# A state-space language tower on Trainium2: dt in four copies in DRAM, read 16 partitions at a time in chunks of four steps

## Chip, cores and metric

The kernel runs on the 8 cores of one Trainium2 chip (trn2). Each core takes 8 of the 64 sequences, by itself; the cores exchange nothing. The metric is the time of one execution on the device in microseconds (us), that of the slowest core.

## The reference, cut to what matters

```python
e = emb_table[x]; h = einsum('bse,de->bsd', e, proj_w)          # 64 sequences x 256 tokens, D = 256
# attention's place is taken by a selective state-space layer, on _layernorm(h):
xz = einsum('bsd,ed->bse', xn, W_in); x_main, z = split(xz, 2)
x_conv = silu(causal_conv4(x_main) + conv_b)
A = -exp(A_log)                                                  # 64 values
dt = softplus(einsum('bsd,ed->bse', x_conv, W_dt) + b_dt)        # (b, s, 256)
Bm, Cm = x_conv @ W_B.T, x_conv @ W_C.T                          # (b, s, 64)
def step(h, inp):                                                # h: (b, 256, 64)
    A_bar = exp(A * dt_t[..., None])
    h = A_bar * h + xc_t[..., None] * B_t[:, None, :]
    y_t = einsum('bdn,bn->bd', h, C_t) + xc_t * Dp
y = scan(step) * silu(z); out1 = y @ W_out.T + residual
# then a feed-forward layer of 1024 hidden units with gelu and two low-rank products per sequence
```

The recurrence runs over the 256 tokens of a sequence one after the other. Its decay, exp(A * dt), differs for each token, channel (256) and state (64).

## The kernel before, in words

**Layout of the scan.** A core's 8 sequences stand as G = 4 groups of NB = 2. The 128 partitions are the NB = 2 sequences of a group times the N = 64 states: partitions 0 to 63 belong to sequence b = 0 and 64 to 127 to b = 1. In the free dimension lie the 4 groups with D = 256 channels each, 1024 values, in two halves (HALVES) of two groups. The state ring HR holds H_RING = 4 steps of it.

**One step of the scan (T = 0 to 255).** ScalarE makes the decay in place, AR <- exp(ACOL * AR), 128x1024 (line 885). VectorE and GpSimd multiply it with the state of the step before: GpSimd the first 256 columns (line 668), VectorE the other 768 in two instructions (line 1109). TensorE forms x times B of the step in PSUM (scan_u, line 1361; from the tiles RM and LS, whose rows come from DRAM). VectorE adds it, in two halves, giving HR (line 1117). TensorE multiplies HR with C into Y (scan_y, line 1378). ScalarE works AHEAD = 2 steps ahead.

**Where the decay's input comes from.** dt(token, channel) has to stand in all 64 partitions of its sequence. It is made for a tile of TU = 32 tokens of 8 sequences (UNITS = 8 tiles; 128 partitions are 8 sequences x Q = 16 tokens, twice), in the tile PK (line 1024). SyncE (SP) writes it to DRAM, to the tensor rows_dt (`dts` in the code), of two slots, for even and odd tiles (write_dt, line 412). load_dt (lines 431 to 445) reads it back: a chunk is CHUNK = 2 steps of all four groups, and it is loaded with two DMAs, one for each b, each into 64 partitions. The source has a broadcast dimension of 64, so each partition gets the same four runs (one a group) of 2 steps x 256 channels x 4 bytes = 2 KB. AR has CHUNKS = 6 slots of one chunk, 12 steps. A chunk is loaded into its slot when VectorE and GpSimd have used the last step of the chunk that was there (lines 439 and 440), and ScalarE waits for it once a chunk (line 884).

**What else SP's queue does.** Its order is written out by hand. For each step t of a tile SP issues, as the tables SP_LATE and SP_NEXT say: load_dt, if t is a chunk's first step; at t = 16, 18 and 20 the writes of the three bf16 parts (hi, mid, lo) of x and B to rows_x and rows_b (lines 400 and 404); at t = 19 the write of dt; at t = 22 and, for the other half of the tile, at t = 1 of the next, load_rows (line 427), which reads rows of x and B into RM and LS. These are eight DMAs a half tile, each into NPROD = 9 partitions, RM's with runs of 8 KB and LS's with runs of 4 KB. The outputs are stored from ScalarE's queue (line 863). The rest of a tile's work (projections and convolution of the next tile, steps LATE and EARLY; feed-forward of the one before, steps BACK) is put between the steps of the scan on each engine by the slot tables at lines 79 to 108.

**Who waits for the write of dt.** SP, before the first chunk of a tile (line 436), and VectorE, before it overwrites PK for the next tile (line 1023). Both wait for the count of a completed DMA, 16.

Of the kernel before, what the change touches and what calls it, by code (L numbers as in the profile page):

```python
# [5 lines left out]
F32 = mybir.dt.float32  # L6
# [5 lines left out]
BATCH, SEQ, D, N, E, H = 64, 256, 256, 64, 64, 1024  # L12

G, NB = 4, 2
# [4 lines left out]
T2, Q = 2, 16  # L19
# [22 lines left out]


H_RING = 4
CHUNK, CHUNKS = 2, 6
AHEAD = 2
POOL_COLS = 256
LORA_ROWS = 4 * S
# [67 lines left out]
def build(nc, idx, table, proj, win, wdtb, wc2, wout, w1, w2, lng, lnb, convw, convb, alog,  # L116
          dp, bdt, b1, b2, scale, ident, own, half, maskq, xs, bs, dts, out):
    ctx = ExitStack()
    with ctx:
        def sb(name, shape, dt=F32):  # L120
            return ctx.enter_context(nc.sbuf_tensor(name, shape, dt))

        def sem(name):
            return ctx.enter_context(nc.semaphore(name))
# [46 lines left out]
        PKX, PKDT = (PK[:, c:c + XW].rearrange("p (h d) -> p h d", h=T2) for c in (0, XB))  # L171
# [13 lines left out]
        AR = sb("AR", [128, CHUNKS, G, CHUNK, D])  # L185
# [46 lines left out]
        dt_written = [sem(f"dt_written_{par}") for par in ("even", "odd")]  # L232
        dt_loaded = [sem(f"dt_loaded_{slot}") for slot in range(CHUNKS)]
# [51 lines left out]
        def decay(T, g=slice(0, G)):  # L285

            return AR[:, T // CHUNK % CHUNKS, g, T % CHUNK, :]
# [45 lines left out]
        def late(engine, me, n, first=False):  # L333
            return Front(engine, me, n, first)
# [48 lines left out]
        def _(sp):  # L383
# [25 lines left out]
            def write_dt(n, first=False):  # L409

                late(sp, None, n, first).after("dve", "dt")
                sp.dma_start(dts[n % 2].rearrange("h p d -> p h d"), PKDT).then_inc(dt_written[n % 2], 16)

            def load_rows(h):

# [15 lines left out]
            def load_dt(c):  # L431

                n, local = divmod(c * CHUNK, TU)
                h, q = divmod(local, Q)
                if local == 0:
                    sp.wait_ge(dt_written[n % 2], (n // 2 + 1) * 16)
                if c >= CHUNKS:
                    T = (c - CHUNKS + 1) * CHUNK - 1
                    sp.wait_ge(v_done, HALVES * (T + 1))
                    sp.wait_ge(v_pool_done, T)  # L440
                src = dts[n % 2, h].rearrange("(g b q) d -> b g (q d)", b=NB, q=Q)
                for b in range(NB):
                    x = src[b][:, q * D:(q + CHUNK) * D].unsqueeze(0).broadcast_to([N, G, CHUNK * D])
                    sp.dma_start(AR[N * b:N * (b + 1), c % CHUNKS].rearrange("p g t d -> p g (t d)"), x
                                 ).then_inc(dt_loaded[c % CHUNKS], 16)

            def lora_rows():

# [2 lines left out]
                for i in range(4):  # L451
# [4 lines left out]
                    for r in range(4):  # L456
                        row = LORA_ROWS * r + S * i
                        sp.dma_start(E2[row:row + S, i * N:(i + 1) * N],
                                     HNP[q:q + Q * (S - 1) + 1:Q, h, r, :]).then_inc(lora_rows_loaded, 16)

            steps = {name: write_part(name) for name in parts} | {"dt": write_dt, "rows0": load_rows(0)}
            LATE = by_slot(SP_LATE, steps)
            NEXT = by_slot(SP_NEXT, {"rows1": load_rows(1)})
# [3 lines left out]
            for c in range(CHUNKS):  # L467
                load_dt(c)
            for m in range(UNITS):
                for t in range(TU):  # L470
                    c = (m * TU + t) // CHUNK + CHUNKS - 1
                    if t % CHUNK == 0 and m + t and c < SEQ // CHUNK:
                        load_dt(c)
                    if m:
                        for step in NEXT.get(t, []):
                            step(m)
                    if m + 1 < UNITS:
                        for step in LATE.get(t, []):
                            step(m + 1)
                    if m == 1 and t == LORA_SLOT:  # L480
                        lora_rows()
# [237 lines left out]
        def _(act):  # L719
# [158 lines left out]
            def scan_step(T):  # L878

                if T >= SEQ:  # L880
                    return
                if T % CHUNK == 0 or T == 1:
                    c = T // CHUNK
                    act.wait_ge(dt_loaded[c % CHUNKS], (c // CHUNKS + 1) * (16 * NB))
                f(decay(T), decay(T), ACT.Exp, scale=ACOL[:, 0:1]).then_inc(a_ready, 1)  # L885

            for t in range(TU):
# [14 lines left out]
            for T in range(1, AHEAD):  # L902
                scan_step(T)
            for m in range(UNITS):
                for t in range(TU):
                    scan_step(m * TU + t + AHEAD)
                    if m:
                        for step in BACK.get(t, []):
                            step(m - 1)
                    if m == UNITS - 1:  # L910
                        for step in HALF_STEPS.get(t, []):
                            step(m)
                    if m + 1 < UNITS:
                        run(LATE, m + 1, t)
                    if m + 2 < UNITS:
                        run(EARLY, m + 2, t)
# [13 lines left out]
        def _(dve):  # L930
# [87 lines left out]
            def dt_post(n, first=False):  # L1018

                c = late(dve, "dve", n, first)  # L1020
                c.after("pool", "cl")
                if not first:
                    dve.wait_ge(dt_written[(n - 1) % 2], ((n - 1) // 2 + 1) * 16)
                c.done(stt(PKDT, DTX[:], 0.0, DW, ALU.max, ALU.add))

            def y_add(v):
# [474 lines left out]
```

## Time and profile before

| | us |
|---|---|
| median of 2 runs | 995.5 |
| the two runs | 989.22, 1001.78 |
| the profiled execution | 995.46 |
| its span, slowest core (7) | 993.0 |
| spans of the 8 cores | 970.9 to 993.0 |

The profile shows one execution on its slowest core. Engines: PE = TensorE (PEld its weight loads), DVE = VectorE, ACT = ScalarE, POOL = GpSimd, SP = SyncE; a q behind a name is the engine's queue, which issues DMAs. A group "line engine op out<-in xcount | busy, mean ns | idle before <-releaser" puts like instructions together; the idle time is that of the engine just before them. "DMA share" is the time of the core's 16 DMA engines in transfers over the stretch times 16; it can come out a little above 1 where transfers overlap. A DMA's issue ends on the queue before its data land.

### The profile page before, as it was taken

What the parts mean: (1) busy time and instruction counts of PE and PEld (TensorE: products, weight loads), DVE (VectorE), ACT (ScalarE), POOL (GpSimd) and SP (SyncE); (2) the same over time, 40 slices, a digit from 0 to 9 for tenths busy, and PEclk for the clock granted to TensorE, in tenths of its full rate; (3) what the DMA queues carried; (4) which work ended last, traced back from release to release, by engine and by line L of the source; (5) the groups of instructions that cost most, each with busy time, mean ns of one, the idle gap of its engine ahead of it and who ended that gap; (6) DMA issues with size and microseconds to landing.
All of it is one profiled execution on the core that took longest, in us unless ns stands there. A gap on an engine that the chain in (4) does not pass through costs nothing. (4 is left out here: it accounts for less than half of the span.)

```text
span 993.0 us, 13755 instructions; the slowest of 8 cores (970.9 to 993.0 us)
## 1 busy us (share of the span) xinstructions
PE 714.1 (72%) x4532; PEld 340.2 (34%) x4532; DVE 733.2 (74%) x1323; ACT 468.6 (47%) x578; POOL 343.7 (35%) x457
## 2 busy tenths in 40 slices
PE   1612656278596789867995788868896797766898
PEld 1401311034233344423342343434343343321456
DVE  1132898668687798958896879877997779696871
ACT  1502572145462466535751665544763476143531
POOL 4121262224432345322732254332633243242220
PEclk9755765565577778876777778875777677865899
DMA  5189999999699998899999999999999999899700
GB/s 150 36 135 197 210 157 139 158 213 197 151 143 153 224 209 181 184 218 201 211 143 175 204 213 196 155 217 185 218 178 183 214 208 202 152 208 222 169 12 11
DMA packets 118825, 172.11 MB, mean 173 GB/s; under 512 B 27649, under 2 KB 49122, under 8 KB 117346
## 3 DMA queue, kind: packets, MB, share of 16 engines
q1 hardware_dynamic: 116370, 166.51, 86.6%
q10 hardware_dynamic: 1872, 4.20, 1.5%
q0 software_dynamic: 512, 0.53, 0.3%
q8 instruction: 36, 0.59, 0.3%
q14 instruction: 35, 0.29, 0.1%
HBM read 152.79 MB, written 18.35 MB: 172 GB/s over the span
## 5 line engine op out<-in xcount | busy, mean ns | idle before, releaser
L885 ACT ACTIVATE AR<-AR,ACOL 128x1024 f32<-128x1024 f32 x255 | 284.4, 1144 | 348.4 <-DMA AR<-rows_dt 348.1
L668 POOL TENSOR_TENSOR V<-AR,HR 128x256 f32<-128x256 f32 x255 | 192.7, 756 | 483.8 <-DVE HR L1117 265.0
L1109 DVE TENSOR_TENSOR V<-AR,HR 128x256 f32<-128x256 f32 x510 | 323.2, 672 | 25.6 <-ACT AR L885 25.6
L1117 DVE TENSOR_TENSOR HR<-V,UA 128x512 f32<-128x512 f32 x256 | 163.2, 676 | 72.2 <-PE UA L1361 63.9
L1378 PE MATMUL Y<-HR,CS 128*32 128x256 f32 x2048 | 213.0, 498 | 0.3 <-issue 0.3
L1117 DVE TENSOR_TENSOR HR<-V,UB 128x512 f32<-128x512 f32 x256 | 163.1, 676 | 32.1 <-PE UB L1361 19.8
L1361 PE MATMUL UA<-RM,LS 18*128 18x256 bf16 x512 | 67.3, 335 | 112.0 <-DMA LS<-rows_b 70.8
L1361 PE MATMUL UB<-RM,LS 18*128 18x256 bf16 x512 | 66.4, 330 | 57.6 <-DVE HR L1117 57.3
L1361 PEld LDWEIGHTS UA<-RM,LS 18*128 18x128 bf16 x512 | 17.5, 99 | 164.2 <-DMA LS<-rows_b 63.3
L1378 PEld LDWEIGHTS Y<-HR,CS 128*32 128x32 f32 x2048 | 45.4, 122 | 81.7 <-issue 70.2
L1332 PE MATMUL BA<-W,HH 128*128 128x256 f32 x240 | 68.9, 425 | 0.0
L1206 PE MATMUL FB<-XNT,WIN 128*128 128x256 f32 x64 | 30.0, 620 | 36.9 <-ACT XNT L738 35.6
L1361 PEld LDWEIGHTS UB<-RM,LS 18*128 18x128 bf16 x512 | 17.6, 99 | 109.2 <-DVE HR L1117 89.0
L1332 PEld LDWEIGHTS BA<-W,HH 128*128 128x128 f32 x240 | 45.8, 206 | 23.7 <-issue 17.7
L1307 PE MATMUL BA<-YT,W 128*128 128x256 f32 x112 | 42.1, 511 | 7.3 <-DMA E<-YM 7.3
L1215 PE MATMUL FB<-WDTB,XCT 128*128 128x256 f32 x64 | 32.3, 657 | 13.7 <-ACT XCT L768 13.7
L1007 DVE SCALAR_TENSOR_TENSOR CV<-XM,CONVW,CV 128x256 f32<-128x256 f32 x48 | 23.8, 536 | 23.0 <-ACT CV L759 22.9
L1307 PE MATMUL FB<-YT,W 128*128 128x256 f32 x112 | 40.2, 492 | 0.0
L1206 PEld LDWEIGHTS FB<-XNT,WIN 128*128 128x128 f32 x64 | 18.0, 310 | 51.4 <-ACT XNT L738 41.4
L851 ACT ACTIVATE HH<-BA,B1C 128x256 f32<-128x256 f32 x28 | 13.2, 470 | 43.6 <-PE BA L1308 43.6
L1307 PEld LDWEIGHTS BA<-YT,W 128*128 128x128 f32 x112 | 24.4, 242 | 25.1 <-issue 19.6
L1307 PEld LDWEIGHTS FB<-YT,W 128*128 128x128 f32 x112 | 23.5, 233 | 17.7 <-issue 9.8
(149 smaller groups left out, 844.4 us busy)
## 6 DMA issues: line engine op xcount, KB each, us to landing
AR<-rows_dt SPq DMA_DIRECT2D x256, 512.0 KB, 17.4
RM<-rows_x SPq DMA_DIRECT2D x64, 144.0 KB
LS<-rows_b SPq DMA_DIRECT2D x64, 72.0 KB
rows_x<-HI SPq DMA_DIRECT2D x16, 192.0 KB, 8.4
rows_x<-MID SPq DMA_DIRECT2D x16, 192.0 KB, 8.5
rows_x<-LO SPq DMA_DIRECT2D x16, 192.0 KB, 9.5
W<-in_w ACTq DMA_DIRECT2D x2, 1024.0 KB, 8.9
rows_dt<-PK SPq DMA_DIRECT2D x8, 256.0 KB, 8.0
```

The lines of the kernel that those rows point to most:

```text
L668: tt(V[:, 0, cols], decay(T, 0), HR[:, (t - 1) % H_RING, 0, cols], ALU.mult).then_inc(v_pool_done, 1)
L851: c.done(f(HH[:, k, toks(v)], hidden_bank(v, k)[:, toks(v)], func, bias=B1C[:, k:k + 1]))
L885: f(decay(T), decay(T), ACT.Exp, scale=ACOL[:, 0:1]).then_inc(a_ready, 1)
L1007: last = stt(CV[part % 2][:, k], XM[:, k, :, at:at + TU], CONVW[:, k, at:at + 1], CV[1 - part % 2][:, k], ALU.mult, ALU.add)
L1109: tt(by_g(V[:, e, cols]), decay(T, g), by_g(HR[:, (t - 1) % H_RING, e, cols]), ALU.mult).then_inc(v_done, 1)
L1117: tt(HR[:, t % H_RING, e], V[:, e], U[T % 2][e][:, :], ALU.add).then_inc(h_done, 1)
L1206: last = mm(FB[:, part * TOK:(part + 1) * TOK], WIN[:, k, part * 128:(part + 1) * 128], XNT[:, k, :], start=(k == 0), stop=(k == K2 - 1))
L1215: last = mm(dst[:, place * width:(place + 1) * width], lhs[:, k, h * 128:(h + 1) * 128], rhs[:, k], start=(k == 0), stop=(stop and k == K2 ...
L1307: mm(dst, W1[:, k, col:col + 128], tile(v).HNT[:, k, toks(v)], start=(k == 0), stop=False)
L1332: mm(dst, HH[:, k, h * 128:(h + 1) * 128], W2[:, k, :], start=(k == 0), stop=False)
L1361: last = mm(U[T % 2][e][:, g * D:(g + 1) * D], LS[rows, g, t % Q, :], RM[rows, g, t % Q, :], start=True, stop=True, tile_position=(row, 0))
L1378: last = mm(Y[32 * g:32 * g + 32, h * D:(h + 1) * D], CS[:, t // QT % 2, t % QT, g, :], HR[:, t % H_RING, g // PH, g % PH * D:(g % PH + 1) ...
```

## The change

A new constant COPIES = 4. The tensor rows_dt gets a dimension of four copies, and write_dt writes dt four times, one DMA a copy. CHUNK goes from 2 to 4 and CHUNKS from 6 to 3, so AR keeps its size of 12 steps. load_dt loads a chunk with 8 DMAs in place of 2: for each copy and each b one DMA into 16 partitions, N * b + 16 * copy and the 15 behind it, from that copy, with runs of 4 KB. The counts of the waits follow: 64 for a write of dt, 128 for a loaded chunk.

```diff
 H_RING = 4
-CHUNK, CHUNKS = 2, 6
+CHUNK, CHUNKS = 4, 3
+COPIES = 4
...
             def write_dt(n, first=False):
 
                 late(sp, None, n, first).after("dve", "dt")
-                sp.dma_start(dts[n % 2].rearrange("h p d -> p h d"), PKDT).then_inc(dt_written[n % 2], 16)
+                for copy in range(COPIES):
+                    sp.dma_start(dts[n % 2, copy].rearrange("h p d -> p h d"), PKDT).then_inc(dt_written[n % 2], 16)
...
                 if local == 0:
-                    sp.wait_ge(dt_written[n % 2], (n // 2 + 1) * 16)
+                    sp.wait_ge(dt_written[n % 2], (n // 2 + 1) * (16 * COPIES))
                 if c >= CHUNKS:
                     T = (c - CHUNKS + 1) * CHUNK - 1
                     sp.wait_ge(v_done, HALVES * (T + 1))
                     sp.wait_ge(v_pool_done, T)
-                src = dts[n % 2, h].rearrange("(g b q) d -> b g (q d)", b=NB, q=Q)
-                for b in range(NB):
-                    x = src[b][:, q * D:(q + CHUNK) * D].unsqueeze(0).broadcast_to([N, G, CHUNK * D])
-                    sp.dma_start(AR[N * b:N * (b + 1), c % CHUNKS].rearrange("p g t d -> p g (t d)"), x
-                                 ).then_inc(dt_loaded[c % CHUNKS], 16)
+                for copy in range(COPIES):
+                    src = dts[n % 2, copy, h].rearrange("(g b q) d -> b g (q d)", b=NB, q=Q)
+                    for b in range(NB):
+                        x = src[b][:, q * D:(q + CHUNK) * D].unsqueeze(0).broadcast_to([N // COPIES, G, CHUNK * D])
+                        first_row = N * b + N // COPIES * copy
+                        sp.dma_start(AR[first_row:first_row + N // COPIES, c % CHUNKS].rearrange("p g t d -> p g (t d)"),
+                                     x).then_inc(dt_loaded[c % CHUNKS], 16)
...
-                    act.wait_ge(dt_loaded[c % CHUNKS], (c // CHUNKS + 1) * (16 * NB))
+                    act.wait_ge(dt_loaded[c % CHUNKS], (c // CHUNKS + 1) * (16 * NB * COPIES))
...
-                    dve.wait_ge(dt_written[(n - 1) % 2], ((n - 1) // 2 + 1) * 16)
+                    dve.wait_ge(dt_written[(n - 1) % 2], ((n - 1) // 2 + 1) * (16 * COPIES))
...
-    args.append(nc.dram_tensor("rows_dt", (2, T2, 128, D), F32, kind="Internal").ap())
+    args.append(nc.dram_tensor("rows_dt", (2, COPIES, T2, 128, D), F32, kind="Internal").ap())
```

## Rows read from the trace of the kernel before

**Rows 1.** The page: its head, busy time, DMA in 40 slices, the queues.
```profile
span 993.0 us, 13755 instructions; the slowest of 8 cores (970.9 to 993.0 us)
PE 714.1 (72%) x4532; PEld 340.2 (34%) x4532; DVE 733.2 (74%) x1323; ACT 468.6 (47%) x578; POOL 343.7 (35%) x457
...
DMA  5189999999699998899999999999999999899700
...
DMA packets 118825, 172.11 MB, mean 173 GB/s; under 512 B 27649, under 2 KB 49122, under 8 KB 117346
...
q1 hardware_dynamic: 116370, 166.51, 86.6%
```
**Rows 2.** Waits of all engines: who waited for whom, us, times, longest.
```profile
ACT AR L885 <- DMA AR<-rows_dt: 348.1, 77, 32.6
...
PE UA L1361 <- DMA LS<-rows_b: 70.8, 8, 16.9
```
**Rows 3.** DMA issues: the page's list, and lines 444 and 412 by themselves.
```profile
AR<-rows_dt SPq DMA_DIRECT2D x256, 512.0 KB, 17.4
...
rows_dt<-PK SPq DMA_DIRECT2D x8, 256.0 KB, 8.0
...
L444 SPq DMA_DIRECT2D AR<-rows_dt x256: 573/1812/7227, 62.8 to 928.9; - x128
...
L412 SPq DMA_DIRECT2D rows_dt<-PK x8: 359/772/1110, 52.0 to 832.3; - x8
```
**Rows 4.** Busy time by stretch: the scan, and the time of its loads.
```profile
core 7: us, PE busy (x) PEld busy (x) DVE busy (x) ACT busy (x) POOL busy (x), PEclk, DMA share, GB/s
88.00:960.00 872.00, 658.10 (x4264) 300.92 (x4265) 710.77 (x1265) 442.69 (x529) 321.75 (x424) 0.71 0.95 185
62.80:940.00 877.20, 640.99 (x4134) 292.20 (x4134) 692.58 (x1234) 432.37 (x520) 315.43 (x416) 0.71 0.97 188
```
**Rows 5.** The same view of four stretches of different loads.
```profile
23.00:24.00 1.00, 0.00 (x0) 0.00 (x0) 0.00 (x0) 1.00 (x2) 0.19 (x1) 1.00 1.08 410
...
58.50:65.50 7.00, 1.12 (x4) 0.72 (x4) 2.10 (x5) 0.00 (x0) 0.00 (x0) 0.50 0.61 83
429.00:444.00 15.00, 12.64 (x91) 5.38 (x88) 11.71 (x20) 6.64 (x9) 5.46 (x8) 0.65 1.06 223
444.40:446.00 1.60, 1.60 (x17) 0.84 (x15) 0.00 (x0) 1.60 (x3) 0.27 (x1) 1.00 1.04 334
```
**Rows 6.** DMA queues from 429 to 444 us: packets, MB, share of 16 engines.
```profile
DMA packets 1729, 3.35 MB, mean 223 GB/s; under 512 B 98, under 2 KB 98, under 8 KB 1728
...
q1 hardware_dynamic: 1728, 3.34, 106.2%
```
**Rows 7.** DMA queues from 444.4 to 446 us; q10 is ScalarE's.
```profile
q1 hardware_dynamic: 148, 0.28, 53.8%
q10 hardware_dynamic: 133, 0.26, 50.0%
```
**Rows 8.** DMA queue of ScalarE from 25.2 to 25.8 us.
```profile
q10 hardware_dynamic: 202, 0.11, 59.1%
```
**Rows 9.** Issues of line 427, the loads of rows: ns min/median/max.
```profile
L427 SPq DMA_DIRECT2D RM<-rows_x x64: 298/430/2514, 55.5 to 874.5; - x64
L427 SPq DMA_DIRECT2D LS<-rows_b x64: 413/432/2374, 55.8 to 875.0; - x64
```
**Rows 10.** The chain that ended last: start us, us, what; its first steps.
```profile
925.80 0.73 DVE HR L1117 x2
...
928.19 0.73 DVE HR L1117 x2
...
930.57 0.73 DVE HR L1117 x2
```
**Rows 11.** Waits of SP's own queue.
```profile
SPq L444 <- DVE V L1109: 119.0, 72, 6.4
SPq L440 <- POOL V L668: 66.8, 23, 5.2
```

## The prediction, made before the changed kernel was timed

> **What bounds the kernel now.** I read the page first, then the waits, then the DMA by stretches. On the page the DMA engines are busy for eight tenths or more of every slice but one from the third to the thirty-seventh, and one queue, SP's, holds 86.6% of all their time; VectorE, the busiest engine, has 74% [rows 1]. The list of waits says who pays: ScalarE's exponential of the decay (line 885) waits 348.1 us, in 77 pieces, for the loads of dt, and TensorE's first product waits 70.8 us for a load of rows behind them [rows 2]. The rest of the scan's idle time follows from these two. The loads of dt are 256 DMAs of 512 KB, 134.2 MB of the program's 172.1 MB, each landing 17.4 us (median) after its issue [rows 1, 3]. From the first of them (62.8 us) to the last landing (about 940) the DMA engines are busy 97% of the time, at 188 GB/s [rows 4]. So the bound is the transport of dt. Were it free, VectorE's own 710.8 us between 88 and 960 us would be next [rows 4], in a time of 88 + 711 + 33 = 832 us at the least.
>
> The next question is why the DMA engines, always busy, move so little. Four stretches tell it [rows 5]:
> - The store-free stretch from 429 to 444 us holds almost only loads of dt: 223 GB/s, share 1.06, which is 13.1 GB/s for each busy engine (3.34 MB over 1.062 x 16 engines x 15 us) [rows 5, 6].
> - From 23 to 24 us a weight of 128 partitions comes in: 410 GB/s, 24 a busy engine.
> - From 58.5 to 65.5 us the loads of rows are nearly alone, each into nine partitions with nine engines: 83 GB/s, 9.2 for each of the nine.
> - From 444.4 to 446 us the 256 KB store of an output passes between the loads of dt and takes half of the engines' time; the rest of it moves 0.28 MB of dt in a share of 53.8%, 20.3 GB/s a busy engine, against 13.1 without the store [rows 6, 7].
>
> The first three put the rate in the order of the partitions that a DMA writes: 128, 64, 9. A load of dt writes 64. The fourth says that the loads of dt slow each other down: with half of them out of the way, those left are over half as fast again.
>
> Two things could be shared there: the place read (all 16 engines read the same 2 KB at once) or the place written. One row speaks on it. The bias row B2B is loaded into 128 partitions from one single 1 KB row, so all its readers share a place; from 25.2 to 25.8 us, mostly filled by it, its queue moves 0.11 MB in a share of 59.1% of 0.6 us, 19 GB/s a busy engine, in pieces half as long as those of dt [rows 8]. A common source doesn't hold it to 13. And the loads of rows, whose partitions read different rows, are the slowest of all. So I take the written side to be the limit, and the number of partitions of one DMA to be what counts.
>
> **The change, part by part.**
>
> *The shape of the loads.* Bytes stay: 64 chunks of 2 MB in place of 128 of 1 MB. A chunk is now 8 DMAs, of 16 partitions, four runs of 4 KB each: each engine serves one partition of a DMA in place of four. Issue order is copy by copy, so the 16 engines all write partitions 0 to 15, then 64 to 79, then 16 to 31, and so on. No row of before has a load of 16 partitions. The bounds come from both sides. Slow end: a straight line between the 83 GB/s of nine partitions and the 223 of 64 gives 83 + 7/55 x 140 = 101 GB/s for DMAs that pass one at a time. Fast end, if the engines get a DMA or more apart and so work on different partitions: the 223 of today or, at the best, the 410 of 128 partitions. The row nearest is that of nine partitions, and by its 9.2 GB/s an engine 16 engines make 147 GB/s. There the next DMA writes partly the same few partitions; here the next one writes others, and an engine that is ahead is out of the way of the rest. So I take a little more, 160 GB/s (10 an engine).
> Today dt alone takes 134.2 MB / 223 GB/s = 602 us of the 877 us in which the DMA engines are the bound; at 160 it takes 839. Nothing hides the difference, as these engines are busy 97% of that time: +237 us. At 101 GB/s it is 1,329 us, +727; at 223, nothing; at 410, 327 us, after which VectorE is the bound.
>
> The Trainium skill has a rule on it, which speaks against this change: in SBUF — State Buffer, Door 1: The DMA port swizzle, a DMA's bandwidth follows how many of 16 ports its partitions reach, and it gives 104 GB/s for partitions 0 to 15, 196 for 0 to 63 and 328 for 0 to 127. The trace agrees in order and in the ratio of the last two (223 and 410); no run here shows the first yet. By 104 the dt loads would take 1,290 us, +688. The same page says of two DMAs on partitions 0 and 64 that they gain 6% over one, which the 223 of today, with its alternating halves, bears out.
>
> *The writes of dt.* Four in place of one for each of the eight tiles: 24 more of 256 KB, 6.3 MB, on SP's queue (line 412; the eight of today cost 0.36 to 1.1 us of issue each and land in 8.0 us [rows 3]). They leave all 128 partitions. At the 334 GB/s of the stretch with the store they take 19 us, at 410 they take 15; I take 18, all of it on the bound resource. The bounds are 0, if they fall into gaps, and 25. The wait for them before a tile's first chunk comes 13 steps later and costs nothing.
>
> *Issues.* 512 DMAs in place of 256. One of today takes at least 0.57 us, and mostly stands at 1.8 because the queues behind are full; a short one (line 427) takes 0.43 [rows 3, 9]. A chunk of 8 so takes 3.4 us, one for every four steps, and four steps last 9.5 us even where nothing holds VectorE: three undisturbed steps near the end start 2.38 us apart [rows 10]. SP stays ahead: 0. If an issue took 2.4 us or more it would be the bound; no row says so.
>
> *Depth.* 12 steps of buffer as before, refilled by four in place of two: a chunk is issued 8 to 12 steps ahead of use, before 10 to 12. Eight steps of 3.4 us (872 us / 256 [rows 4]) are 27 us, against a landing of 17.4. SP already waits on VectorE and GpSimd before line 444 and 440, 119.0 and 66.8 us in all [rows 11], so the buffer is a limit at times; I put 0 on it, with up to 15 us against. The first chunk holds 2 MB in place of 1 MB before step 1 can start, but these bytes are needed anyway. What queues behind SP's wait for a free chunk is the rest of SP's list (rows, parts); it waits for the same steps as before, or two later.
>
> *Sum.* The profiled execution took 995.46 us (span 993.0), the median of the runs shown is 995.5, so both are one. 995.5 + 237 + 18 = 1250 us.
>
> **The rivals.**
> - *In step.* The 16 engines never get apart and each DMA passes at the rate of its partitions: +688 to +727 + 18, so about 1,700 us. For it: the loads of dt hold 223 GB/s for 15 us on end without a sign of engines going separate ways [rows 5]. Against it: an engine that gets ahead here soon writes elsewhere, which today takes 16 runs of 2 KB, then only four runs of 4 KB.
> - *Spread.* The engines get apart by some DMAs, and any place has two at work, as now: 223 GB/s again. Then 995.5 + 18 and some 0 to -10 for longer runs: about 1,005 us, no change. For it: chunks of eight DMAs leave an engine room to lead. Against it: each chunk must be whole before its steps run, which gathers them again.
> - *The other side: the read is the limit.* If 16 readers of one 2 KB run in DRAM are what holds 13.1 GB/s, runs of 4 KB and four copies lift the loads towards 410 GB/s; it decides from about 240 GB/s on, where the saving passes the 18 us of writes and 2%. Then VectorE is the bound, 832 us at the least, and with the waits on its products some 880 us. For it: the store of [rows 7] is no reader of dt either, so that stretch fits this as well, and the readers do share each run. Against it: the bias row. The skill's Perfetto Trace Analysis, DMA Optimizations, would side with it: transfers of 4 KB in place of 2 KB can improve throughput much; no row of dt here is of 4 KB.
> - *The chunk.* The rate stays and the shallower refill costs a wait a chunk: 64 times half a us, 1,045 us.
>
> **How the numbers follow.** Forecast 0.53 (its own range 1,080 to 1,480), in step 0.12, spread 0.12, the read 0.20, the chunk 0.03. 2% is about what a measurement of this kernel tells from no change: faster 0.20, within 0.12, slower 0.68. Both signs are in, so the range is wide: 890 to 1,500 leaves out most of the in-step case and about half of the read's, 2 in 10 in all.
>
> **What would show it.** Right: stretches of dt alone at 140 to 180 GB/s with a DMA share of 1; line 885 waiting for dt some 600 us in place of 348; VectorE's busy 733 us unchanged in a span of 1,250; VectorE down to 60%. In step: 100 to 115 GB/s there. Spread: 223. The read: over 300, line 885 hardly waiting for DMA. Wrong altogether, if SP's issues of line 444 stand without a pause at low DMA share, or if the DMA share of the scan falls well under 0.9.

## The result, and the profile after

The changed kernel takes 1436.6 us (median of 1436.51 and 1436.74), the kernel before 995.5: a ratio of 1.443, 95% interval 1.404 to 1.482. It is much slower, on the side of the forecast (1,250), and 187 us beyond it. In some runs the cores of one die show a lower granted clock and the run takes some per cent longer: the times below are medians of all runs, the ratios leave such runs out, and four of the profiles below (the longer chunk alone, the four writes in the kernel before, the two queues, the last kernel) are of such runs.

The page of the changed kernel; its first lines answer to [rows 1]:

```profile
span 1434.6 us, 13974 instructions; the slowest of 8 cores (1380.9 to 1434.6 us)
PE 772.9 (54%) x4532; PEld 359.0 (25%) x4532; DVE 728.6 (51%) x1323; ACT 463.5 (32%) x578; POOL 347.6 (24%) x457
...
DMA  4599999999999989999999989999899999999930
...
DMA packets 96683, 178.44 MB, mean 124 GB/s; under 512 B 32129, under 2 KB 59746, under 8 KB 95202
...
q1 hardware_dynamic: 94226, 172.82, 91.4%
```

VectorE has the same work (728.6 us, 733.2 before) in a span 442 us longer. The bytes are up by the 6.3 MB of the extra writes. The DMA engines are still busy in every slice but the ends, and move 124 GB/s in place of 173. Who pays is in the waits, of all engines (as [rows 2]) and of SP's queue (as [rows 11]); the columns are us in all, times, longest:

```profile
ACT AR L889 <- DMA AR<-rows_dt: 832.0, 60, 52.0
```

```profile
SPq L442 <- POOL V L672: 475.2, 46, 30.5
...
SPq L448 <- DVE V L1113: 39.3, 40, 1.6
```

ScalarE's decay waits 832 us for dt (348 before). SP stands 515 us waiting for a free slot of AR (186 before): the queue that issues has time to spare, so the 512 issues are not the bound.

Two stretches with almost nothing but loads of dt, and the whole time of these loads, answer to [rows 4, 5]. The columns are start:end, length, busy time of PE, PEld, DVE, ACT, POOL, granted clock, DMA share, GB/s:

```profile
573.00:618.00 45.00, 22.36 (x146) 11.36 (x142) 24.22 (x44) 11.44 (x15) 9.43 (x13) 0.75 1.05 123
745.00:792.00 47.00, 21.82 (x142) 10.91 (x140) 23.84 (x43) 11.44 (x15) 9.43 (x13) 0.73 1.05 121
...
62.00:1370.00 1308.00, 691.55 (x4099) 307.46 (x4100) 683.03 (x1223) 422.81 (x513) 317.51 (x413) 0.62 0.99 130
```

And the queue of SP from 573 to 618 us, as in [rows 6]:

```profile
q1 hardware_dynamic: 1674, 5.49, 104.7%
```

That is 5.49 MB over 1.047 x 16 engines x 45 us = 7.3 GB/s for each busy engine, where the loads of 64 partitions had 13.1. The engines are never idle; each transfer takes longer. The stretch of the DMA engines' bound grew from 877 us [rows 4] to 1,308: 431 of the 442 us.

### The profile page after: what moved, and what is told of

The parts are those of the page before. It is cut to its first block and busy times, and to the rows that moved or that the text cites. A ratio compares the mean times of both kernels' runs of the same rounds, so it can differ in the third digit from the quotient of the medians.

```text
span 1434.6 us, 13974 instructions; the slowest of 8 cores (1380.9 to 1434.6 us)
## 1 busy us (share of the span) xinstructions
PE 772.9 (54%) x4532; PEld 359.0 (25%) x4532; DVE 728.6 (51%) x1323; ACT 463.5 (32%) x578; POOL 347.6 (24%) x457
## 5 line engine op out<-in xcount | busy, mean ns | idle before, releaser
L1113 DVE TENSOR_TENSOR V<-AR,HR 128x256 f32<-128x256 f32 x510 | 318.0, 663 | 285.4 <-ACT AR L889 285.3
L1382 PE MATMUL Y<-HR,CS 128*32 128x256 f32 x2048 | 226.4, 527 | 0.0
L1365 PE MATMUL UA<-RM,LS 18*128 18x256 bf16 x512 | 71.5, 354 | 141.1 <-DVE HR L1121 123.9
L1365 PE MATMUL UB<-RM,LS 18*128 18x256 bf16 x512 | 70.4, 349 | 79.1 <-DVE HR L1121 78.8
L1311 PE MATMUL BA<-YT,W 128*128 128x256 f32 x112 | 48.5, 576 | 33.3 <-DMA E<-YM 22.1
L953 DVE BATCH_NORM_STATS2 ST<-H 128x6 f32<-128x256 f32 x16 | 6.0, 418 | 116.7 <-ACT H L735 116.7
L1323 PE MATMUL FA<-HH,O 128*32 128x256 f32 x96 | 11.6, 633 | 86.5 <-ACT HH L861 86.5
L1311 PE MATMUL FB<-YT,W 128*128 128x256 f32 x112 | 47.3, 565 | 9.3 <-ACT HH L855 9.3
L1261 PE MATMUL FB<-IDENT,XCT 128*128 128x128 f32 x32 | 8.7, 426 | 71.0 <-ACT XA L787 71.0
L1311 PEld LDWEIGHTS BA<-YT,W 128*128 128x128 f32 x112 | 28.0, 276 | 55.5 <-issue 35.1
```

The source lines that it names most:

```text
L1113: tt(by_g(V[:, e, cols]), decay(T, g), by_g(HR[:, (t - 1) % H_RING, e, cols]), ALU.mult).then_inc(v_done, 1)
L1261: last = nc.tensor.transpose(FB[:, h * D + k * 128:h * D + (k + 1) * 128], XCT[:, k, h * 128:(h + 1) * 128], IDENT[:])
L1311: mm(dst, W1[:, k, col:col + 128], tile(v).HNT[:, k, toks(v)], start=(k == 0), stop=False)
L1323: last = mm(q_bank(v)[32 * r:32 * r + 32, toks(v)], O2[:, k, :], HH[:, K2 * r + k, toks(v)], start=(k == 0), stop=(k == K2 - 1), tile_posi ...
L1365: last = mm(U[T % 2][e][:, g * D:(g + 1) * D], LS[rows, g, t % Q, :], RM[rows, g, t % Q, :], start=True, stop=True, tile_position=(row, 0))
L1382: last = mm(Y[32 * g:32 * g + 32, h * D:(h + 1) * D], CS[:, t // QT % 2, t % QT, g, :], HR[:, t % H_RING, g // PH, g % PH * D:(g % PH + 1) ...
```

## The experiments

Where an interval stands, it is that of the ratio to the kernel before, run on the same chip. Where none stands, the ranges are given. The kernel before took 992.9 us beside the first four kernels below (the longer chunk, the one copy, every fourth partition, 32 neighbours), a median of 1011.1 (993.5 to 1038.3) beside the spread runs in it, the four writes, the DMA for each group and the two queues, and 1005.1 (1000.2 to 1017.1) beside the other four. So differences of 10 us or so between kernels of different groups are not told. The rates of "dt alone" are read from stretches like the two above.

**Parts of the change.** First the longer chunk by itself, in the kernel before:

```diff
-CHUNK, CHUNKS = 2, 6
+CHUNK, CHUNKS = 4, 3
```

> The kernel before with chunks of four steps alone (64 partitions a DMA, one copy). Written side (the rate follows the partitions one DMA reaches): 995 us within 2%, dt alone at 223 GB/s as before. Read side (16 readers of one short run are the limit): runs of 4 KB give more, over 250 GB/s and under 950 us. If the coarser refill were what costs, it shows here: 1,100 us or more.

It took 1027.5 us (1018.2 to 1036.7), the kernel before 992.9 (992.3 to 1011.7).

```profile
427.00:451.00 24.00, 17.27 (x126) 8.78 (x124) 20.94 (x40) 7.80 (x11) 10.25 (x14) 0.86 1.02 209
```

Runs of 4 KB into 64 partitions move 209 GB/s, not more than the 223 of runs of 2 KB. Length of run is no lever here. The forecast of 995 us within 2% is missed a little: one run of each enters the comparison, 1018.2 and 992.9, so the chunk costs some 25 us, on thin evidence. It is far from the loss of the change.

Then the copies: the changed kernel with its 512 loads of 16 partitions, but dt written once and every load from that one copy.

```diff
-                for copy in range(COPIES):
-                    sp.dma_start(dts[n % 2, copy].rearrange("h p d -> p h d"), PKDT).then_inc(dt_written[n % 2], 16)
+                sp.dma_start(dts[n % 2, 0].rearrange("h p d -> p h d"), PKDT).then_inc(dt_written[n % 2], 16)
...
-                    src = dts[n % 2, copy, h].rearrange("(g b q) d -> b g (q d)", b=NB, q=Q)
+                    src = dts[n % 2, 0, h].rearrange("(g b q) d -> b g (q d)", b=NB, q=Q)
```

> The changed kernel, but dt is written once and all DMAs of 16 partitions read that one copy. Written side: no slower than the changed kernel, 1,400 to 1,437 us (the 18 us of writes saved), dt alone at 122 GB/s as there. Read side: the readers share one place again, so slower than 1,437.

1412.6 us (1411.3 to 1413.9), dt alone at 126 GB/s:

```profile
723.00:768.00 45.00, 21.34 (x142) 10.81 (x140) 23.73 (x43) 11.43 (x15) 9.30 (x13) 0.74 1.05 126
```

The four copies bring nothing, and their writes cost 1436.6 - 1412.6 = 24 us, or 20 if each is taken against the kernel before beside it (995.5 and 992.9). Nearly all the loss is in the shape of the loads.

**Which partitions.** The prediction took the number of partitions of a DMA to be what counts. This kernel keeps the number, the copies, the issues and the bytes, and only takes every fourth partition of the 64 in place of 16 neighbours:

```diff
-                        first_row = N * b + N // COPIES * copy
-                        sp.dma_start(AR[first_row:first_row + N // COPIES, c % CHUNKS].rearrange("p g t d -> p g (t d)"),
+                        rows = slice(N * b + copy, N * b + N, COPIES)
+                        sp.dma_start(AR[rows, c % CHUNKS].rearrange("p g t d -> p g (t d)"),
```

> The changed kernel (four copies, 16 partitions a DMA, chunks of four), but a DMA writes every fourth partition of the 64 (copy, copy + 4, ...) in place of 16 neighbours. If the number of partitions of a DMA sets the rate (the line I drew between 9 and 64), it stays at 1,437 us. If it is which partitions are written together, each four engines that met in one place now spread as in the kernel before: 223 GB/s, about 1,010 us. Read side: 1,437, nothing changed there.

980.7 us (980.2 to 981.2). Two stretches of dt alone, and ScalarE's wait:

```profile
526.00:548.00 22.00, 13.28 (x90) 7.16 (x90) 16.82 (x32) 5.29 (x7) 7.79 (x10) 0.78 1.04 227
632.00:653.00 21.00, 14.24 (x103) 7.36 (x100) 17.84 (x34) 6.60 (x8) 8.48 (x12) 0.84 1.03 234
```

```profile
ACT AR L889 <- DMA AR<-rows_dt: 328.5, 38, 42.4
```

The choice of partitions alone gives back 456 us. 16 partitions move 227 to 234 GB/s if they are spread over the half, 121 to 126 if they are neighbours. The number of partitions of a DMA does not set the rate.

The next kernel takes 32 neighbours (one copy, two pieces for each b, chunks of four):

```diff
+PIECES = 2
...
+                        first_row = N * b + N // PIECES * part
+                        sp.dma_start(AR[first_row:first_row + N // PIECES, c % CHUNKS].rearrange("p g t d -> p g (t d)"),
```

> One copy, chunks of four, DMAs of 32 neighbouring partitions. By the number of partitions it lies between the changed kernel's 122 GB/s and 223: 150 GB/s or so, 1,200 us. By which partitions are written together, if 32 more partitions add nothing to what 32 reach: 223 GB/s, about 995 us. Read side: as x1.

1003.4 us (1001.5 to 1005.3):

```profile
527.00:549.00 22.00, 15.57 (x113) 7.87 (x111) 19.67 (x38) 6.23 (x8) 9.79 (x13) 0.84 1.04 219
```

32 neighbours are as fast as 64 (209 in chunks of four, 223 in chunks of two). So the upper 32 partitions of a half add nothing to what the lower 32 reach, and 16 neighbours reach about half of it.

**The read side.** In these kernels each partition of a group reads a run of its own in place of one that all share. The kernel before first:

```diff
-                    x = src[b][:, q * D:(q + CHUNK) * D].unsqueeze(0).broadcast_to([N, G, CHUNK * D])
+                    at = dts[n % 2, 0, Q * b + q:Q * b + q + 1, 0:1]
+                    x = bass.AP(tensor=at.tensor, offset=at.offset,
+                                ap=[[2 * D, N], [NB * Q * D, G], [1, CHUNK * D]])
```

> The kernel before, but each of the 64 partitions of a DMA reads its own 2 KB of dt in place of one common run (the rows of other tokens, so the decays are those of other tokens; bytes and DMAs as before). Written side: 995 us within 2%, dt alone at 223 GB/s. Read side: faster, over 250 GB/s, under 950 us.

923.4 us (922.3 to 924.5), a ratio of 0.929 (0.924 to 0.934). This I had not expected. The wait for dt fell to 238.4 us, but dt alone is as before:

```profile
498.00:507.00 9.00, 7.59 (x52) 3.54 (x52) 9.00 (x18) 4.57 (x6) 4.61 (x6) 0.81 1.07 223
```

The gain is elsewhere: in the stretch of each tile in which SP also writes the parts of x and B and dt to DRAM (from the first of these issues to 6 us behind the last). Three of its seven, with the slowest and the fastest:

```profile
244.00:272.00 28.00, 24.71 (x158) 11.85 (x158) 19.50 (x31) 15.86 (x21) 9.53 (x12) 0.76 0.92 212
...
449.00:478.00 29.00, 26.87 (x146) 11.16 (x146) 24.56 (x40) 15.41 (x21) 11.19 (x15) 0.61 0.98 236
...
651.00:676.00 25.00, 22.82 (x119) 9.98 (x113) 21.85 (x36) 12.08 (x16) 10.21 (x13) 0.62 1.04 263
```

Three of the same stretches of the kernel before, again with the slowest and the fastest; the second is of the same tile as that above. I had not read these rows when I predicted:

```profile
143.00:183.00 40.00, 23.22 (x164) 5.66 (x162) 35.44 (x68) 8.62 (x10) 17.07 (x23) 0.50 0.91 140
...
487.00:521.00 34.00, 29.56 (x202) 14.09 (x202) 31.29 (x57) 21.33 (x25) 14.12 (x19) 0.80 0.96 160
...
708.00:739.00 31.00, 29.21 (x193) 12.94 (x190) 28.79 (x52) 23.15 (x27) 12.93 (x17) 0.72 0.95 206
```

There are seven such stretches behind the first 100 us. Added up they last 243 us in the kernel before (31 to 40 each, 140 to 206 GB/s) and 183 with runs of their own (23 to 29, 212 to 263 GB/s): 60 of the 72 us between 995.5 and 923.4. In this shape of the loads a common source costs nothing while only dt passes, and up to a third of the rate beside the writes (160 against 236 GB/s). As it takes the decays of other tokens, this kernel is a measurement, no version to use; so are the next two.

The same change in the changed kernel, with its 16 neighbours:

```diff
-                        x = src[b][:, q * D:(q + CHUNK) * D].unsqueeze(0).broadcast_to([N // COPIES, G, CHUNK * D])
+                        row = Q * b + q
+                        at = dts[n % 2, 0, 0, row:row + 1, 0:1]
+                        x = bass.AP(tensor=at.tensor, offset=at.offset,
+                                    ap=[[8 * D, N // COPIES], [NB * Q * D, G], [1, CHUNK * D]])
```

> The changed kernel's 16 neighbouring partitions and chunks of four, dt written once, but each partition reads its own 4 KB run (other tokens' dt, so the decays are those of other tokens). If the loss of the changed kernel is all on the written side: as x2, about 1,400 us, dt alone at 122 to 126 GB/s. If common reads have a part in it: x5 gained 7%, so 1,310 us or less.

1407.5 us (1390.2 to 1424.8), beside the 1412.6 of the one copy with a common source:

```profile
548.00:592.00 44.00, 21.40 (x141) 10.74 (x139) 23.45 (x42) 11.43 (x15) 9.17 (x12) 0.74 1.05 124
```

Nothing is left to the read side in the loss: the 124 GB/s are those of the places written. The stretches of writes are no shorter either, 252 us in seven against 249 with the common source. So beside writes the common source costs time in loads of 64 partitions, and none in loads that are slower anyway.

**The other end of the written side.** Here a chunk of two steps is one DMA into all 128 partitions in place of two into 64:

```diff
-                for b in range(NB):
-                    x = src[b][:, q * D:(q + CHUNK) * D].unsqueeze(0).broadcast_to([N, G, CHUNK * D])
-                    sp.dma_start(AR[N * b:N * (b + 1), c % CHUNKS].rearrange("p g t d -> p g (t d)"), x
-                                 ).then_inc(dt_loaded[c % CHUNKS], 16)
+                at = dts[n % 2, 0, q:q + 1, 0:1]
+                x = bass.AP(tensor=at.tensor, offset=at.offset,
+                            ap=[[D, 128], [NB * Q * D, G], [1, CHUNK * D]])
+                sp.dma_start(AR[:, c % CHUNKS].rearrange("p g t d -> p g (t d)"), x
+                             ).then_inc(dt_loaded[c % CHUNKS], 16)
```

> The kernel before with one DMA of 128 partitions for a chunk of two steps, each partition reading its own run (the decays are those of other tokens; same bytes). Against x5, the same with 64 partitions (923 us), it widens only the written side. Written side: dt alone at 350 GB/s or more, then VectorE is the bound: 850 to 880 us. If something else stands at 223 GB/s: 923 us.

891.5 us (889.9 to 895.1), a ratio of 0.888 (0.880 to 0.897). A stretch of dt alone, ScalarE's wait, and the busy times of the page:

```profile
408.00:412.00 4.00, 4.00 (x18) 2.74 (x14) 3.42 (x9) 3.97 (x6) 0.00 (x0) 0.69 1.05 387
```

```profile
ACT AR L885 <- DMA AR<-rows_dt: 73.2, 16, 34.5
```

```profile
PE 685.2 (77%) x4532; PEld 330.7 (37%) x4532; DVE 730.4 (82%) x1323; ACT 465.7 (52%) x578; POOL 343.9 (39%) x457
```

387 GB/s, and with them the wait is nearly gone and VectorE, busy 82%, is the bound. This is close to the 410 GB/s of the weight's 128 partitions [rows 5], now in a load of dt. That its DMAs are twice as long is not the reason, as DMAs of 1 MB into 64 partitions moved 209 (the chunk of four above). Two limits of the test: the runs of neighbouring partitions overlap here by one of their two rows, and 128 partitions with a common source were not run. Beside the kernel of 64 partitions with runs of their own (923.4 us) it is only 32 us faster, as VectorE takes over.

**The price of the writes.** The kernel before with dt written four times and read from one copy:

```diff
+COPIES = 4
...
-                sp.dma_start(dts[n % 2].rearrange("h p d -> p h d"), PKDT).then_inc(dt_written[n % 2], 16)
+                for copy in range(COPIES):
+                    sp.dma_start(dts[n % 2, copy].rearrange("h p d -> p h d"), PKDT).then_inc(dt_written[n % 2], 16)
```

> The kernel before with dt written four times and one copy read: the price of the writes alone. My sum: +18 us, 1,013 us (0 to +25). x2 against the changed kernel gave 24.

1068.9 us (1053.3 to 1079.7), a ratio of 1.063 (1.051 to 1.074): 62 us of 995.5, where the same writes cost 24 in the shape of the change. One of its seven stretches of writes:

```profile
415.00:457.00 42.00, 39.82 (x230) 17.68 (x227) 33.87 (x62) 20.53 (x24) 14.09 (x19) 0.63 0.90 140
```

The seven together last 279 us, 36 more than before. These are 36 of the 74 us between the spans of the two profiled executions (1066.9 and 993.0); where the rest is, these runs don't tell. That the common source makes these stretches dear fits the spread runs above, but a kernel with both wasn't run, so this part is argued.

**Order and queues.** The kernel before with one DMA for each group and b, so that the halves of the partitions alternate every 128 KB in place of 512:

```diff
-                for b in range(NB):
-                    x = src[b][:, q * D:(q + CHUNK) * D].unsqueeze(0).broadcast_to([N, G, CHUNK * D])
+                for g in range(G):
+                    for b in range(NB):
+                        x = src[b][g:g + 1, q * D:(q + CHUNK) * D].unsqueeze(0).broadcast_to([N, 1, CHUNK * D])
```

> The kernel before, each DMA cut into four, one for each group, b = 0 and b = 1 in turn: an engine writes 4 runs of 2 KB into one half of the partitions before it changes to the other, in place of 16. If two engines that meet keep a gap of a few runs, most of their time is now apart: over 260 GB/s for dt alone and 900 to 970 us. If they stay in step, 223 GB/s and 995 us. If SP's 8 issues a chunk of two steps cost too much (0.43 us each, 3.4 us of a 5 to 6 us chunk, besides the rows), slower, 1,030 us.

974.7 us (973.4 to 977.6), a ratio of 0.982 (0.978 to 0.986). Over a stretch of mostly dt, with the first writes of x and B at its end, it moves 236 GB/s:

```profile
350.00:378.00 28.00, 25.33 (x160) 12.17 (x158) 21.92 (x35) 21.17 (x29) 15.78 (x19) 0.76 0.99 236
```

A small, sure gain, for four times the issues, and neither of the two rates forecast. The common source is as before, and yet the seven stretches of writes last 191 us in place of 243 (186 to 200 GB/s): how much a common source costs there depends on the order of the loads too. The next kernel sends the loads of b = 1 from ScalarE's queue, so that both halves could be written at once:

```diff
-                for b in range(NB):
+                for b in range(1):
...
+                src = dts[n % 2, h].rearrange("(g b q) d -> b g (q d)", b=NB, q=Q)
+                x = src[1][:, q * D:(q + CHUNK) * D].unsqueeze(0).broadcast_to([N, G, CHUNK * D])
+                act.dma_start(AR[N:2 * N, c % CHUNKS].rearrange("p g t d -> p g (t d)"), x
+                              ).then_inc(dt_loaded[c % CHUNKS], 16)
```

> The kernel before, with the loads of b = 1 issued from ScalarE's queue: each engine takes runs from both queues in turn, one into each half of the partitions, as in the stretch with the output store (20.3 GB/s a busy engine). Written side: 280 to 330 GB/s for dt alone, so VectorE becomes the bound: 880 to 940 us, unless ScalarE stands in full queues while it issues. Read side: the same run is still read by 16 engines, 995 us.

992.4 us (975.9 to 1009.0), a ratio of 0.981 (0.971 to 0.992). A stretch of almost only dt, in which ScalarE's queue has 45.7% of the DMA engines' time and SP's 57.2%:

```profile
653.00:668.00 15.00, 11.68 (x90) 5.87 (x86) 15.00 (x27) 7.26 (x10) 6.36 (x9) 0.89 1.03 234
```

Its waits:

```profile
ACT AR L885 <- DMA AR<-rows_dt: 165.1, 31, 45.0
...
ACT AR L885 <- DVE V L1129: 85.2, 36, 4.5
```

```profile
SPq L440 <- POOL V L668: 357.2, 80, 15.0
```

The rate is 234 GB/s, not the 280 to 330 forecast: DMAs for the two halves in flight together do not reach the 387 of one DMA over both. The wait for dt is halved (348 to 165 us), but ScalarE now also waits for VectorE to free the slot that it is to load (85.2 us), with the decay queued behind, and SP stands 357.2 us for GpSimd's use of a slot. The program as a whole gains little; 880 to 940 us was forecast.

**Both together.** Every fourth partition, but with one copy of dt (the edit of the third kernel and that of the second):

> x3 (16 partitions a DMA, every fourth, chunks of four) with dt written once and all reading that copy. If the four copies do nothing for the reads, the writes saved show alone: x3 minus 24 us, 957 us. If they help the reads beside the writes of rows, the two cancel, 975 to 985 us, or it is slower than x3.

974.3 us (963.9 to 977.8), a ratio of 0.971 (0.964 to 0.978):

```profile
517.00:538.00 21.00, 13.52 (x86) 7.17 (x78) 17.29 (x33) 6.34 (x8) 7.89 (x11) 0.78 1.03 240
618.00:640.00 22.00, 18.46 (x144) 9.74 (x142) 21.82 (x44) 7.80 (x9) 10.13 (x14) 1.00 1.04 226
```

By its ratio it is the fastest of the kernels with the decays of the right tokens, and it beats both kernels of this case. Against the kernel before beside it, the third kernel had 980.7 / 992.9 = 0.988, so the three extra writes cost about 17 us here, and the copies give nothing back. Its stretches of writes sum to 175 us in place of 243. Last, DMAs of the same 256 KB made otherwise, 64 partitions of one group, chunks of four:

```diff
+                for g in range(G):
...
+                        x = src[b][g:g + 1, q * D:(q + CHUNK) * D].unsqueeze(0).broadcast_to([N, 1, CHUNK * D])
+                        sp.dma_start(AR[N * b:N * (b + 1), c % CHUNKS, g:g + 1].rearrange("p g t d -> p g (t d)"), x
+                                     ).then_inc(dt_loaded[c % CHUNKS], 16)
```

> One copy, 64 partitions a DMA, one group a DMA, chunks of four: an engine writes four runs of 4 KB into one half of the partitions, then four into the other, as in y1, with half of x7's issues. If the length of a stay in one half is what made x3 and x7 faster, it equals y1: 955 to 975 us.

997.2 us (973.5 to 1001.9) beside 1005.1 (1000.2 to 1017.1) of the kernel before: not told from it; the one run that could enter a ratio is that of 973.5 us. The rate of dt alone says more:

```profile
301.00:316.00 15.00, 10.62 (x70) 5.38 (x69) 14.63 (x27) 5.17 (x6) 5.84 (x8) 0.79 1.04 238
```

With one copy and chunks of four, DMAs of 1 MB into 64 partitions moved 209 GB/s, those of 512 KB into 32 neighbours 219, these of 256 KB into 64 partitions 238, and those of 256 KB into every fourth partition 226 to 240. So for the rate it is enough that the halves alternate more often; that the partitions are every fourth adds nothing to see. Whether this also gives the whole 2 to 3% of time of the two faster kernels stays open.

## Why the prediction was right and where it missed

**The bound: right.** Dt's transport bounds both kernels. The kernel of 128 partitions shows the next one too: VectorE, 730 us busy in 891, close to the 880 put on that case.

**The time: in the range, with luck in it.** The step from partitions to rate was wrong in form and too high in size, and the sum that it went into erred the other way; with the right rate that sum gives 1,511 us (below), outside the range of 890 to 1,500.

**The side: right, shown from both ends.** The limit lies on the written side. Runs of their own leave the 223 of 64 partitions at 223 and the 123 of 16 neighbours at 124; a wider DMA lifts 223 to 387. The bias row [rows 8] had told this much.

**The form of the step: wrong.** "The number of partitions of one DMA to be what counts" fell with the third kernel: 16 partitions move 121 or 230 GB/s, by where they lie. The Trainium skill had it in the section that the prediction cites: in SBUF — State Buffer, Door 1: The DMA port swizzle, bits 2 to 4 and bit 6 of a partition's number choose its port, so 16 neighbours reach four ports, 32 neighbours eight, 64 neighbours the same eight, and 128 all sixteen. By it every fourth partition of 64 reaches eight as well. The traces agree in the order of these classes: 121 to 126, 219, 223, 387, and 226 to 240 GB/s for every fourth. They don't agree in the figure: the 104 GB/s given for the first is too low for loads that follow each other without a gap, and the measured 122 counts. I had taken only the column of figures from it, not the rule.

**The mis-sized term: 160 GB/s.** It measured 122. I had set it 9% above the row of nine partitions, because an engine that gets ahead would write elsewhere. No such gain shows. The in-step case gave 100 to 115 GB/s and the forecast's own signs 140 to 180, so the truth lies between the two, nearer to in step. The wait of ScalarE came out at 832 us, with 600 forecast, and VectorE at 51%, with 60. By 122 the sum of the prediction would be 134.2 MB / 122 GB/s - 602 = +498 us, and 1,511 in all. Measured are 431 - 24 = 407 us for this term. The 91 us between come from the 602, which took all of dt to pass at 223 GB/s before. In the seven stretches of writes it never did: they last 243 us before and 249 us in the kernel of 16 neighbours with one copy. The narrow loads cost next to nothing there; that the wide ones were already held up by their common source fits the 183 us that they need with runs of their own. The loss is all outside: 877 - 243 = 634 us before, 1308 - 267 = 1,041 after (its own seven sum to 267).

**The read costs nothing: wrong in part.** It is no part of the loss, but runs of their own take 7% off the kernel before. The prediction looked only at stretches free of stores; one from 487 to 521 us would have shown 160 GB/s at a share of 0.96.

**The writes of dt: +18 taken, 20 to 24 measured** in the changed kernel, 18 of them in its seven stretches of writes (267 us against 249). In the kernel before they cost 62, over the bound of 25, and about half of that falls on the stretches just named. **Issues: 0, right**, by SP's 515 us of waiting. **Depth, chunk and run length:** the depth term was 0, with up to 15 us against, and one rival had 0 to -10 for longer runs, another 32 us for the chunk; the chunk alone cost 25 us by one run of each kernel (35 by medians of wide ranges), over the 15, and 4 KB runs gave no rate (209 GB/s). That speaks here against the rule of the Trainium skill (Perfetto Trace Analysis, DMA Optimizations) weighed in the read rival. **Spread, and the read rival,** are ruled out by 122 GB/s and by the one copy's 1,413 us.

## What to carry to other kernels

Where the DMA engines are all busy and the rate is low, look at which partitions one DMA writes, not only at how many: here 16 neighbours moved 122 GB/s, 16 spread ones about 230, and one DMA over all 128 moved 387. Before multiplying a rate from a clean stretch by all bytes, read the rate in the stretches with other traffic too; here a quarter of the time ran at 140 to 206 GB/s in place of 223. And test a change's parts alone: the four copies, its visible core, gave nothing and cost some 20 us, and the choice of the partitions gave nearly all of the loss.

## What the runs showed that I had not expected

- 16 partitions next to each other take 121 to 126 GB/s, the same number at steps of four 226 to 240, and 32 neighbours 219.
- Into one half of the partitions at a time, the rate of dt alone rises as each DMA gets shorter and the halves alternate more often: 209 GB/s at 1 MB a DMA, 219 to 223 at 512 KB, 238 at 256 KB. Two queues, one for each half, give 234.
- A source run that 64 partitions share is free in a stretch of loads alone (223 GB/s either way), but costs beside writes to DRAM: 140 to 206 GB/s against 212 to 263 with runs of their own. With 16 neighbours a DMA it costs nothing even there (249 us of such stretches against 252).
- The same 6.3 MB of writes cost 20 to 24 us in one shape of the loads and 62 in another.
- Two steps more in a chunk, at the same depth of 12 steps, seem to cost some 2.5%, by one run of each kernel.
